# Block-diagonal keys written by DMA, one transfer per head, in place of GpSimd products with a mask

### What is the reference?

```python
def layer0(ctx, x):                          # shortened
    v, k, q = ctx_h @ wv, ctx_h @ wk, x_h @ wq       # per head, 16x16 weights
    scores = einsum('bqhd,bkhd->bhqk', q, k)
    attn = softmax(where(mask == 0, -1e20, scores) / sqrt(256))
    x = layernorm(einsum('bhqk,bkhd->bqhd', attn, v) @ w_out + b_out + x, g1, beta1)
    return layernorm(relu(x @ w_ff1 + b_ff1) @ w_ff2 + b_ff2 + x, g2, beta2)

def layer1(x, ctx, mask):
    q, k, v = x @ W_Q.T, ctx @ W_K.T, ctx @ W_V.T    # then split into 16 heads
    p = softmax(where(mask == 1, -1e9, q @ k.T / sqrt(16)))
    return layernorm((p @ v) @ W_O.T + x, gamma, beta)
```

### What was edited?

The GpSimd products and the VectorE copies of the first batch are gone. GpSimd zeroes both `k_bd` tiles once, and SyncE then issues one DMA for each of 8 heads, layer and batch, which moves the 16 rows of that head from `k_s` to its columns in `k_bd` (pieces of 77 float32, 308 bytes; 128 of them in a DMA of layer 0, 64 in one of layer 1). The score units wait for all eight DMAs at their first unit. SyncE's loop is written out, and its load of `x_n` now stands ahead of the store of the output.

```diff
+            def keys_to_blocks(layer, b):
+                sp.wait_ge(k_b_ready[layer], nth(b, 1))
+                for r in range(HH):
+                    rows = slice(r * HD, (r + 1) * HD)
+                    if layer == 0:
+                        h = r % BH
+                        dst = k_bd[0][rows].rearrange("p r c (n h) k -> p (r c n) h k", n=BANKS)[:, :, h, :]
+                        src = k_s[0][rows].rearrange("p r c n k -> p (r c n) k")
+                    else:
+                        dst = k_bd[1][rows].rearrange("p r c h k -> p (r c) h k")[:, :, r, :]
+                        src = k_s[1][rows].rearrange("p r c k -> p (r c) k")
+                    sp.dma_start(dst.bitcast(F32), src.bitcast(F32)).then_inc(k_bd_moved[layer], 16)
...
             sp.dma_start(wk1[:], d["wk1"]).then_inc(ld_kv1w, 16)
             sp.dma_start(wv1[:], d["wv1"]).then_inc(ld_kv1w, 16)
+            sp.wait_ge(k_bd_zeroed[0], 1)
+            keys_to_blocks(0, 0)
+            sp.wait_ge(k_bd_zeroed[1], 1)
 
             def body(i, b, p, t):
+                if p is not None:
+                    if later(p):
+                        sp.wait_ge(scores_mm[1], nth(p - 1, UNITS * BANKS, UNITS * BANKS - 1))
+                    keys_to_blocks(1, p)
...
+                if more(b):
+                    sp.wait_ge(scores_mm[0], nth(b, UNITS * BANKS, UNITS * BANKS - 1))
+                    keys_to_blocks(0, b + 1)
+                    sp.wait_ge(y_ready[0], nth(b, 1))
+                    sp.dma_start(x_n[:], of_batch(d["x_n"], b + 1)).then_inc(ld_xn, 16)
                 if t is not None:
                     sp.wait_ge(o_ready, nth(t, 2, 1))
                     sp.dma_start(of_batch(out, t), o_n[:]).then_inc(stored, 16)
-                if more(b):
-                    sp.wait_ge(y_ready[0], nth(b, 1))
-                    sp.dma_start(x_n[:], of_batch(d["x_n"], b + 1)).then_inc(ld_xn, 16)
...
-            iterations(sp, body, last_tail)
+            iterations(sp, body, last_tail, rolled=False)
...
-                if qt == 0:
-                    pe.wait_ge(k_bd_ready[layer], nth(b, 2 * EC, 2 * half + 1))
-                    if layer == 0 and not later(b):
-                        pe.wait_ge(k_bd_first, half + 1)
+                if u == 0:
+                    pe.wait_ge(k_bd_moved[layer], 16 * HH * b + 16 * HH)
...
-            dve.wait_ge(ld_side_mask, 16)
-            dve.wait_ge(k_b_ready[0], 1)
-            for c in range(EC):
-                copy_low_keys_0(c)
...
                 if more(b):
+                    act.wait_ge(k_bd_moved[0], 16 * HH * b + 16 * HH)
                     high_part(k_s[0], ring[2][:, 0:EC * BANKS * KEYS], k_mm[0], nth(b + 1, 1), k_a_ready[0])
...
+                    if p is not None:
+                        act.wait_ge(k_bd_moved[1], 16 * HH * p + 16 * HH)
                     high_part(k_s[1], ring[1][:, 0:EC * KEYS], k_mm[1], nth(b, 1), k_a_ready[1])
...
-            pool.wait_ge(ld_side_mask, 16)
-            block_keys(0, 0)
+            for layer in range(2):
+                pool.memset(k_bd[layer][:].bitcast(F32), 0.0).then_inc(k_bd_zeroed[layer], 1)
...
             def body(i, b, p, t):
-                if p is not None:
-                    if later(p):
-                        pool.wait_ge(scores_mm[1], nth(p - 1, UNITS * BANKS, UNITS * BANKS - 1))
-                    block_keys(1, p)
...
-                if more(b):
-                    pool.wait_ge(scores_mm[0], nth(b, UNITS * BANKS, UNITS * BANKS - 1))
-                    block_keys(0, b + 1)
```

More of the change, by code:

```diff
@@ L86, in build @@
         head_mask = sb("head_mask", [P, HH])
-        side_mask = sb("side_mask", [P, BH])
         v_mask = sb("v_mask", [P, 2, 2 * PAIRS, PW])
@@ L165, in build @@
         ld_fold = sem("ld_fold")
-        ld_side_mask = sem("ld_side_mask")
         ld_v_mask = sem("ld_v_mask")
@@ L202, in build @@
         shift_ready = sem("shift_ready")
-        k_bd_first = sem("k_bd_first")
         beta1_ff2_ready = sem("beta1_ff2_ready")
@@ L210, in build @@
         x_b_ready = sem("x_b_ready")
-        k_bd_ready = pair("k_bd_ready")
+        k_bd_zeroed = pair("k_bd_zeroed")
+        k_bd_moved = pair("k_bd_moved")
         ctx_a_ready = sem("ctx_a_ready")
@@ L252, in build, with iterations @@
         block = ctx.enter_context(nc.Block())
-        def iterations(eng, body, last_tail):
+        def iterations(eng, body, last_tail, rolled=True):
             body(0, 0, None, None)
             body(1, 1, 0, None)
-            with eng.Fori(2, B - 1) as i:
-                body(i, i, i - 1, i - 2)
+            if rolled:
+                with eng.Fori(2, B - 1) as i:
+                    body(i, i, i - 1, i - 2)
+            else:
+                for i in range(2, B - 1):
+                    body(i, i, i - 1, i - 2)
             body(B - 1, B - 1, B - 2, B - 3)
@@ L289, in _ @@
             load_ctx_t(0, 0)
-            sp.dma_start(side_mask[:], d["side_mask"]).then_inc(ld_side_mask, 16)
             load_mask(0, 0)
@@ L735, in low_scaled_weight @@
                                          ALU.mult, ALU.subtract).then_inc(done, 1)
[L737 to L742, removed]
             dve.memset(prob[:, HH * K_A:], 0.0).then_inc(pad_ready, 1)
@@ L1165, in _ @@
         def _(pool):
[L1166 to L1182, removed]
             def block_values_0(b):
@@ L1335 @@
         "head_mask": head_mask,
-        "side_mask": (row[:, None] % SIDE // HD == np.arange(BH)[None, :]).astype(np.float32),
         "v_mask": v_mask,
```

### Where does the old version spend its time?

The page is one execution under the profiler, slowest core; times in us unless marked ns, Lnnn a source line. Parts: engine busy times, 40 slices in busy tenths (PEclk is TensorE's granted clock), DMA queues, the critical chain, the costliest instruction groups (busy, mean ns, idle before and its releaser), DMA issues.

```text
span 444.9 us, 8168 instructions
## 1 busy us (share of the span) xinstructions
PE 375.0 (84%) x2862; PEld 359.3 (81%) x2862; DVE 338.2 (76%) x684; ACT 172.1 (39%) x347; POOL 206.6 (46%) x193
## 2 busy tenths in 40 slices
PE   2967889899999499968999499976999499948784
PEld 2867789799999499958999499976999499947773
DVE  4785657876799867996689948997689956994474
ACT  2552424444545225441535315441535324430240
POOL 2366811681159603692068612693067710392051
PEclk9985889999999799996999889997999799997895
DMA  8913010301000410041000310022000110000001
GB/s 258 396 38 122 1 31 1 112 12 33 1 0 1 145 31 0 0 141 34 0 0 0 145 31 0 0 83 92 0 0 1 47 33 1 1 24 1 0 2 47
DMA packets 11459, 20.78 MB, mean 47 GB/s; under 512 B 2704, under 2 KB 4272, under 8 KB 11056
## 3 DMA queue, kind: packets, MB, share of 16 engines
q1 hardware_dynamic: 11152, 19.94, 13.3%
q10 hardware_dynamic: 288, 0.59, 0.4%
HBM read 18.43 MB, written 2.10 MB: 46 GB/s over the span
## 4 chain that ended last, share of the span: by engine, by line
PE 64%; DVE 20%; issue 7%; DMA 3%; ACT 2%; SPq 2%; POOL 1%; DVEq 0%; POOLq 0%; ACTq 0%
PE ring L349 27%; PE p_v L402 10%; DVE h_s L727 8%; PE p_s L349 6%; DVE h_s L729 6%; PE p_t L389 4%; PE p_v L405 4%; PE ring L437 3%; PE p_s L371 3%; DMA x_t<-in_x_t 3%; PE p_s L375 2%; PE ring L421 2%; DVE diff L786 1%; ACT w L1050 1%; PE ring L417 1%
## 5 line engine op out<-in xcount | busy, mean ns | idle before, releaser
L349 PE MATMUL ring<-w_s,h_s 128*128 128x256 f32 x384 | 62.4, 332 | 40.3 <-DVE h_s L729 40.3
L349 PEld LDWEIGHTS ring<-w_s,h_s 128*128 128x128 f32 x384 | 59.3, 240 | 42.2 <-DVE h_s L729 39.6
L1019 ACT ACTIVATE prob_t<-p_t 128x640 f32<-128x640 f32 x64 | 45.2, 706 | 80.5 <-PE p_t L390 79.9
L1009 ACT ACTIVATE prob<-diff 128x512 f32<-128x512 f32 x64 | 40.9, 638 | 83.4 <-DVE diff L786 83.2
L1175 POOL TENSOR_TENSOR k_bd<-k_s,side_mask 128x616 fp32r<-128x616 f32 x30 | 37.0, 1256 | 64.4 <-ACT k_s L1025 50.8
L402 PE MATMUL p_v<-v_bd,prob_t 128*128 128x34 f32 x512 | 65.2, 273 | 1.8 <-ACT prob_t L1019 1.8
L402 PEld LDWEIGHTS p_v<-v_bd,prob_t 128*128 128x128 f32 x512 | 63.8, 195 | 3.3 <-ACT prob_t L1019 2.6
L779 DVE TENSOR_REDUCE neg_max<-p_s 128x4 f32<-128x308 f32 x128 | 57.5, 472 | 9.1 <-PE p_s L375 5.1
L1191 POOL TENSOR_TENSOR var_eps<-mean_var,eps 128x2 f32<-128x2 f32 x23 | 4.5, 197 | 117.1 <-DVE mean_var L813 58.6
L786 DVE TENSOR_TENSOR diff<-p_s,neg_max 128x308 f32<-128x308 f32 x128 | 54.6, 467 | 0.1
L349 PE MATMUL ring<-xn_s,w_s 128*128 128x256 f32 x384 | 49.7, 286 | 0.0
(11 more groups left out here) (103 smaller groups left out, 686.2 us busy)
## 6 DMA issues: line engine op xcount, KB each, us to landing
ctx_t<-in_ctx_t SPq DMA_DIRECT2D x16, 256.0 KB, 3.5
x_t<-in_x_t SPq DMA_DIRECT2D x7, 512.0 KB, 4.0
ctx_ab<-in_ctx_ab SPq DMA_DIRECT2D x8, 256.0 KB, 3.9
w<-in_w SPq DMA_DIRECT2D x2, 1024.0 KB, 10.1
x_n<-in_x_n SPq DMA_DIRECT2D x8, 256.0 KB, 2.7
out<-o_n SPq DMA_DIRECT2D x7, 256.0 KB, 2.0
rows<-in_rows SPq DMA_DIRECT2D x1, 1024.0 KB, 10.0
m_i<-in_mask SPq DMA_DIRECT2D x8, 77.0 KB, 2.3
```

The lines of the kernel that those rows point to most:

```text
L349: last = pe.matmul(o, lhs(l), rhs(r), start=start and n == 0, stop=stop and n == 2)
L1019: act.activation(prob_t[:], pt_flat, ACT.Copy).then_inc(prob_t_ready[layer], 1)
```

### How long did it take before?

| quantity | before |
|---|---|
| median of 3 executions (lowest, highest) | 444.95 us (443.17, 446.23) |
| span of the profiled execution (its own time) | 444.9 us |
| TensorE matmul busy | 375.0 us (84%) |
| VectorE busy | 338.2 us (76%) |
| GpSimd busy | 206.6 us (46%) |
| of it, products that write `k_bd` (30 of layer 0, 32 of layer 1) | 37.0 + 46.5 us |
| ScalarE busy | 172.1 us (39%) |
| chain that ended last: PE, DVE, POOL | 64%, 20%, 1% |
| lines L727 and L729 (VectorE, write `h_s`) in that chain | 8% + 6% |
| first score product with `k_bd`, batch 0 | starts at 10.96 us |
| a later batch: low keys of layer 0 done, first score product with them | 225.75 us, 239.87 us |

### What happened to the run time?

Faster: a run takes 5.6% less time than it did.

The changed kernel took 420.1 us in the median (419.15 to 421.99), the one before 445.59 us (443.17 to 446.23). The ratio is 0.9435, with a 95% interval of 0.9387 to 0.9484: about 25 us faster. The profiled execution spans 420.1 us.

The account below looks back on a forecast made before the run. The prediction took TensorE's 40.3 us of waiting for VectorE's last `h_s` splits, slowed beside GpSimd's products, as the time to win. It summed 445 - 30 (splits) + 11 (late start) to 426 us, range 412 to 440 us.

Parts of the forecast that it names:

- The two engines hinder each other on SBUF: VectorE's splits of `h_s` take 1.33 and 1.60 us beside GpSimd's `k_bd` products, against 0.41 and 0.69 us at the least.
- Two pairs of splits in each batch fall from 2.9 to 1.1 us, the add on `x_n` still covers one split: 3.8 us a batch, 30 us in eight: VectorE's two pairs of `h_s` splits after the one beside GpSimd's add shorten, gaining about 30 us over eight batches.
- The gain equals the shortened wait: TensorE's 40.3 us wait for `h_s` can hold the gain of about 30 us, which enters the sum as 445 - 30.
- The first key DMAs land behind the weight loads, first scores near 24 us, a loss of 11 us: At the start, first scores move from 10.96 to near 24 us; 11 of these 13 us count as loss.
- In later batches 14 us suffice for the DMAs: After the first batch, keys have 14 us from ready at 225.75 us to the first score at 239.87 us, which should do.
- the way to a slower kernel: Eight small-piece DMAs landing one after another take 18.4 us, over 4 us late in each of seven batches: about 457 us.

### Why was the prediction right, and where its sizes were off?

The main cause of the measured outcome: GpSimd's products for the layer 1 blocks ran beside VectorE's splits of `h_s` (a cast for the high part, a subtraction for the low part) and held them up, and TensorE waited for the last of these splits in every batch. In the kernel before, moving the products elsewhere in GpSimd's order, with the same work and no DMA, brought 446.9 us down to 405.4 us; products of the same size put back into the changed kernel, into a tile that nothing reads, brought 420.1 us up to 457.7 us.

- *The two engines hinder each other on SBUF.* Right that they hinder each other, and the trace shows it as waiting. In the kernel before, each of the 27 casts of `h_s` that started while a GpSimd instruction ran ended 0.28 to 0.29 us behind the end of that instruction, however early it had started (they took 0.83 to 1.51 us), and each of the 26 such subtractions about 0.55 us behind it; those that started beside none took 0.41 to 0.43 and 0.69 us. With the products gone the cast fell from 1.33 to 0.43 us in the median and the subtraction from 1.60 to 0.69 us. With memsets in the products' place, which read nothing, the kernel took 428.2 us: the subtraction stayed at 0.69 us in all 21 cases beside a memset, but the cast went on waiting, and 18 of 18 ended 0.28 us behind the memset. So reading by GpSimd is what seems to hold the subtraction up, and writing is enough to hold the cast up. The Trainium skill, SBUF — State Buffer, section Who interferes with whom, states that a VectorE instruction with two SBUF inputs contends with a GpSimd instruction that reads SBUF and not with one that only writes; the subtraction of 1.60 us beside products and 0.69 us beside memsets agrees.
- *Two pairs of splits in each batch fall from 2.9 to 1.1 us, the add on `x_n` still covers one split: 3.8 us a batch, 30 us in eight.* The mechanism and the pairs were right: in a middle batch the wait fell from 6.07 to 2.14 us, 3.9 us. The two sizes as written give 3.6 us a batch, not 3.8; the pairs of that batch had taken 3.0 to 3.1 us. The step from one batch to eight was mis-sized. The first two batches had waited only 2.39 and 0.64 us, and in the eighth the wait fell by 2.9 us (6.97 to 4.12), so in all it fell by 24.4 us (40.3 to 15.9), not 30.
- *The gain equals the shortened wait.* This step missed a term, and it is larger than the error above. Behind the wait of 6.07 us the next 24 matmuls took 5.49 us at a granted clock of 0.50, the 1.2 GHz level; behind 2.14 us they took 3.03 us at 1.00. Over seven batches the same matmuls took 33.4 us before and 22.9 us after, 10.5 us that the prediction had not counted. Wait and clock together gave about 35 us.
- *The first key DMAs land behind the weight loads, first scores near 24 us, a loss of 11 us.* Right: they started at 23.4 us in place of 10.96 us. With the first batch's layer 0 blocks built by products again in the changed kernel, and their DMAs and the zeroing of their tile left out, the kernel took 409.3 us, 10.8 us less.
- *In later batches 14 us suffice for the DMAs; the way to a slower kernel was eight landings in a row.* Right, and the way to slower did not come: in a later batch SyncE issues the eight in 5.1 us, each lands 2.2 us after its issue in the median, so they overlap, and TensorE waits for key DMAs once in the whole run, at the start. (Its price of 457 us adds up to 456: 426 us and seven times 4.3.)

The forecast of 426 us was 6 us high, because the uncounted clock (10.5 us) outweighed the overcounted waits (about 6 us). That it came so close is in part luck, as the two errors point opposite ways.

### What carries over to other kernels?

Where VectorE instructions with operands in SBUF take several times their least duration, look at what GpSimd runs at that moment; the cure can be another place in GpSimd's order. Here that alone gave 405.4 us (405.3 to 408.4), and taking the work away by DMA 420.1 us. Most of the difference is the late start: with the first blocks built by products the DMA kernel took 409.3 us (407.2 to 412.9), which is no longer clearly slower. When a wait of TensorE goes, look at the granted clock of the matmuls behind it, as part of the gain can lie there (10.5 of about 35 us here). DMAs issued behind a long row of loads can land late: here 8.4 us after their issue, against 2.2 us in the median of the run. So what the first product needs belongs ahead of the row or on an engine.

### What did the runs show of the hardware?

- A cast or a subtraction on VectorE that started while GpSimd ran a product or an add did not run slowly; it waited for the end of that instruction and ended a fixed time behind it, 0.28 to 0.29 us (cast, 27 of 27 in the kernel before) or about 0.55 us (subtraction, 26 of 26). Beside memsets the cast waited in the same way (18 of 18) and the subtraction did not (21 of 21 at 0.69 us). No program dependence explains this, as in the kernel with products added nothing reads what they write, and its splits took the same 1.44 and 1.59 us.
- Where both engines had instructions in a row, they took turns, one each: beside the products, a cast and a subtraction together took 3.03 us (1.44 + 1.59), and two products 3.0 us (6.03 us for four), while alone they take 1.10 us and 2.4 us (4.77 us for four). Alone the four add up to 3.5 us, so part of an instruction still ran beside the other engine's. VectorE paid by far the most, 2.8 times its time against GpSimd's 1.3.
- In batches three to seven, the 24 matmuls behind the wait for `h_s` took 3.0 to 3.1 us behind waits of 1.2 to 1.3 us (products moved, all five). Behind 2.1 to 2.2 us they took 3.0 to 3.1 us in four batches and 4.55 us in a fifth (changed kernel); behind 2.4 us, 3.10 us in one and 4.2 to 4.5 us in four (memsets); behind 6.1 us, 4.35 to 5.49 us (before). In the eighth batch 48 matmuls took 7.54 us behind 6.97 us (before), but 8.61 us behind 4.12 us (changed). So the wait in front of them matters but does not alone decide the clock; what else does was not tried.
